# Graph kernel, layer 0: moving edges and summing them, from two stages to interleaved chunks; casts of B move to ScalarE

## The chip, the core and the metric

The kernel runs on one NeuronCore of a Trainium2 chip. A core has five engines that run instruction streams of their own, each in order: PE (TensorE, matmuls), DVE (VectorE), ACT (ScalarE), POOL (GpSimd) and SP (SyncE, which here only starts DMAs). They hand work to each other through semaphores: an instruction can wait until a counter has reached a value. The metric is the device time of one execution in microseconds. All data pass through the on-chip memories SBUF (128 partitions) and PSUM (where matmuls accumulate); DRAM is reached by DMA.

## What is computed

Two layers of a graph network on 12500 nodes of 64 features and 400000 edges (`src`, `dst`), sorted by `dst`. The change touches the first layer, whose sum over edges is

```
row = jnp.concatenate([edge_index[0], loop])
col = jnp.concatenate([edge_index[1], loop])
w = jnp.concatenate([edge_weight, jnp.ones((N,), dtype=x.dtype)])
deg = jax.ops.segment_sum(w, row, num_segments=N)
safe = jnp.where(deg > 0, deg, 1.0)
dinv = jnp.where(deg > 0, safe ** (-0.5), 0.0)
norm_w = dinv[row] * w * dinv[col]
agg = jax.ops.segment_sum(norm_w[:, None] * x[col], row, num_segments=N)
return agg @ W.T + b
...
x = _layernorm(x + _L0_gnn_ref(x, edge_index, edge_weight, L0_gnn_W, L0_gnn_b), axis=-1)
x = _layernorm(x + _L1_gnn_ref(x, edge_index, edge_weight1, L1_gnn_W1, ...
```

`edge_index` is `[src, dst]`, and `loop` adds an edge from every node to itself. So a row of `x` is taken at each edge's `dst` and is added up at its `src`. The edges are sorted by `dst`, which makes the taking local, and the adding up is not. The second layer takes `x` at both ends of an edge, applies a small network to it, sums at `dst` and updates the nodes with gates; the change leaves its work as it is.

## The kernel before

The nodes are cut into 98 windows of 128. Edges are worked on in groups of 640, five tiles of 128; there are 625 groups. The stages run one behind the other, with a barrier between them: small tables and `counts` (degrees, and how many edges of each tile go to which window), then `move_rows`, `sum_moved`, `nodes`, `messages` and `update`. The first layer's sum over edges is in the two middle ones.

`move_rows` (L741) writes a copy of the edges' rows into the DRAM region `moved`, ordered by the window of `src`; each window's part there is padded to a multiple of 640 rows. For each group SP loads the `dst` values and the base places (L781, L782). DVE compares them with the node numbers, which gives the one-hot `dst_hot` (L806), and makes a second one-hot of the source windows, `place_hot` (L816). PE gathers the nodes' rows with 15 matmuls (L835; three bf16 parts of each value), sets a mark (L847) and counts the places (L852, L853); where a group's `dst` values reach into another window, gather and comparison are repeated for it. DVE reads five columns of places and casts them to integers (L793, L799). ACT multiplies the five tiles of rows by the edges' weights and adds the `src` lane as a 65th column (L863, L864). POOL then issues five indirect DMAs, called scatters below, one per tile, each of 128 rows of 65 (L873). There are four row buffers; ACT and DVE wait for the scatters of the group four before.

`sum_moved` (L904) reads `moved` back in 723 groups of 640 rows (L940), each of which belongs to one window, and adds it up by lane. DVE compares the lane column of three tiles with the lane numbers (`lane_hot`, L993). ACT does the other two by a distance and a relu (L961, L954; the relu is one group late). POOL subtracts the high halves from the values (`left`, L948) and DVE subtracts again (L996), so that three bf16 parts stand ready. PE sums a group with 15 matmuls (L1014) and DVE adds the result to the node sums (L985), three groups later. There are eight buffers.

Loops are unrolled by their number of buffers (`over_groups`, L92); a turn begins with loading the window numbers of its groups from a table into registers.

`nodes` (L1033) goes over the windows in 14 batches of seven: it adds the node's own row, multiplies by `W`, normalises and computes for the second layer the tables A and B. DVE cuts B into three bf16 parts (`split_bf16`: cast L699, subtract L700, cast L701, subtract L702).

Of the kernel before, what the change touches and what calls it, by code (L numbers as in the profile page):

```python
# [26 lines left out]
P = 128  # L27
# [4 lines left out]
G = 5  # L32
# [5 lines left out]
NQ = (E + NW * (GE - 1)) // GE + 1  # L38
QP = 6
# [4 lines left out]
S = 4  # L44
LAG = 3
# [8 lines left out]
assert TILES == NG * G == NB * BT and NG == 5 * (NB * BT // 25) and NW % UB == 0 and NQ <= P * QP  # L54
# [78 lines left out]
def program(nc, x, src, dst, w, attr, W, b, W1, b1, W2, b2, W_ih, b_ih, W_hh, b_hh, out, places, table, moved, tile_base, a_dram, x1_dram, x1T_dram, attr9, c_dram, b_dram, rel_table, base_dram):  # L133
    with ExitStack() as ctx:
        def sb(name, shape, dt):
# [5 lines left out]
        window_base = sb("window_base", [P, NW], F32)  # L141
# [3 lines left out]
        upto_bf = sb("upto_bf", [P, P], BF16)  # L145
# [3 lines left out]
        zero_bf = sb("zero_bf", [P, 512], BF16)  # L149
# [8 lines left out]
        q_tab = sb("q_tab", [1, P * QP + LAG], I32)  # L158
# [6 lines left out]
        start_row = sb("start_row", [P, NW], F32)  # L165
# [11 lines left out]

        flat = sums
# [3 lines left out]
        constants(nc, lane_row, node_id, window_base, block_col, ident, before, before_bf, upto_bf, ones_bf, ones, eps, zero_bf)  # L182
# [5 lines left out]
        counts(nc, lane_row, ident, ones_bf, ones, before, tables, src_hi, src_lo, weight, moved, places, tile_base, sums, dinv, start_row, q_tab, attr_in_parts)  # L188
        scaled_nodes(nc, x, xs, dinv, tables, acc, node_id, base_col, base_lane)
        move_rows(nc, dst, lane_row, node_id, before_bf, ones_bf, src_hi, src_lo, weight,  # L190
                  step_tab, tables, tile_base, moved)
        sum_moved(nc, lane_row, ones, q_tab, tables, moved, acc)
        nodes(nc, ident, eps, weight, xs, dinv, acc, W_T, b_b, W1_T, b1_b, tables, a_dram, b_dram, x1_dram, x1T_dram)
        counts_row = tables[0:1, 0:2 * NB_ROWS].bitcast(F32)
        messages(nc, dst, attr9, lane_row, node_id, base_col, base_lane, block_col, ones_bf, ones, src_flat, src_hi, src_lo, weight, dst_f, c_parts, rel_tab, sums, counts_row, tables[:, 2 * NB_ROWS:], a_dram, b_dram)
        update(nc, eps, x1_dram, x1T_dram, sums, counts_row, tables, src_flat, edge_cols[:, :, :].rearrange("p a b -> p (a b)"), W_sums, W_nodes, out)


def constants(nc, lane_row, node_id, window_base, block_col, ident, before, before_bf, upto_bf, ones_bf, ones, eps, zero_bf):
    with ExitStack() as ctx:  # L200
        row_i = ctx.enter_context(nc.sbuf_tensor("row_i", [P, P], I32))
        node_i = ctx.enter_context(nc.sbuf_tensor("node_i", [P, NW], I32))
        base_i = ctx.enter_context(nc.sbuf_tensor("base_i", [P, NW], I32))
        block_i = ctx.enter_context(nc.sbuf_tensor("block_i", [P, KB], I32))
        made = ctx.enter_context(nc.semaphore("iotas_made"))
        lanes = ctx.enter_context(nc.semaphore("lanes_made"))
        block = ctx.enter_context(nc.Block())

        @block.gpsimd
        def _(pool):  # L210
            pool.iota(row_i[:, :], [[1, P]], base=0, channel_multiplier=0)
            pool.iota(node_i[:, :], [[P, NW]], base=0, channel_multiplier=1)
            pool.iota(block_i[:, :], [[C, KB]], base=0, channel_multiplier=0)
            pool.iota(base_i[:, :], [[P, NW]], base=0, channel_multiplier=0).then_inc(made, 1)

        @block.vector
        def _(dve):
# [3 lines left out]
            dve.memset(zero_bf[:, :], 0.0)  # L221
            dve.wait_ge(made, 1)
            dve.tensor_copy(lane_row[:, :], row_i[:, :]).then_inc(lanes, 1)
            dve.tensor_copy(window_base[:, :], base_i[:, :]).then_inc(lanes, 1)
            dve.tensor_copy(block_col[:, :], block_i[:, :])
            dve.tensor_copy(node_id[:, :], node_i[:, :]).then_inc(lanes, 1)
            dve.wait_ge(lanes, 3)
# [4 lines left out]
            dve.tensor_scalar(upto_bf[:, :], lane_row[:, :], lane, None, ALU.is_le)  # L232
# [129 lines left out]
def steps_table(nc, dst, before, node_id, table, rel_table, base_dram, sums, step_tab, rel_tab, base_col, base_lane, q_tab):  # L362

    R = NG // G
    with ExitStack() as ctx:
# [22 lines left out]
        back = ctx.enter_context(nc.semaphore("steps_back"))  # L388
# [3 lines left out]
        def _(sp):  # L392
# [7 lines left out]
            sp.dma_start(step_tab[:, 2:NG + 2], table.unsqueeze(0)).then_inc(back, 16)  # L400
            sp.dma_start(rel_tab[:, :, 2:NG + 2], rel_table.unsqueeze(0)).then_inc(back, 16)
            sp.dma_start(base_col[:, :], base_dram.unsqueeze(0).to_broadcast([P, NG])).then_inc(back, 16)
            sp.wait_ge(back, 48)
# [337 lines left out]
def move_rows(nc, dst, lane_row, node_id, before_bf, ones_bf, src_hi, src_lo, weight,  # L741
# [6 lines left out]
    with ExitStack() as ctx:  # L748
# [37 lines left out]
        def _(dve):  # L786
# [14 lines left out]
            def body(g, s, use, windows):  # L801
# [16 lines left out]
                if not is_first(g):  # L818
                    read_places(*last_of(g, s, use))
# [870 lines left out]
```

## Time and profile before

| | us |
|---|---|
| median of 3 runs | 10790.04 (10789.08 to 10796.65) |
| the profiled execution | 10796.32 |
| its span, first to last instruction | 10794.5 |
| first scatter to last | 1284.3 to 5315.8 |
| sum stage | 5322 to 6407 |
| nodes | 6407 to 6587 |
| messages | 6587 to 10606 |
| update | 10606 to 10794 |

All times are positions in one profiled execution, counted from its first instruction. A row of a timeline gives start, duration, engine, line of the kernel, operation, the tiles written and read with their shape, how often it was repeated, and in brackets how long the engine had been idle and who ended this. "issue" is time in which the engine waited for nothing that the profile shows. The mean granted clock of TensorE is 0.56 of full speed over the span.

### The profile page before, as it was taken

To read this page: it belongs to the slowest core of one execution; us is meant where nothing else is said; L and a number is where in the kernel's file an instruction comes from. 1 tells how busy PE (TensorE), PEld (TensorE's weight loads), DVE (VectorE), ACT (ScalarE), POOL (GpSimd) and SP (SyncE) were. 2 spreads that over 40 slices of the span, in tenths; PEclk is the share of its full clock that TensorE was granted. 3 is DMA by queue.
4 is the path that set the end of the run, shared out by engine and by line. 5 is a ranking of instruction groups with operands and counts; after the bars stand their busy time and mean duration, and the time that the engine had idled before them with its cause. 6 is when DMAs were issued, how large, how long until landed. Compare 5 with 4: busy or idle time off the path is not lost. (4 is left out here: it accounts for less than half of the span.)

```text
span 10794.5 us, 233573 instructions
## 1 busy us (share of the span) xinstructions
PE 7087.0 (66%) x59612; PEld 5782.0 (54%) x59613; DVE 5497.5 (51%) x18239; ACT 3047.6 (28%) x10645; POOL 6776.7 (63%) x7028
## 2 busy tenths in 40 slices
PE   5999433333333333333366667999999999999996
PEld 4888311111222222222255555888888888888885
DVE  5888533333333333333499996444444444444445
ACT  4888311111111111111377751111111111111111
POOL 0000177777777777777655534777777777777774
PEclk9999655555555555555555555555555555555556
DMA  6600222322222223232244443333333333333332
GB/s 232 273 0 0 45 77 77 77 77 78 77 77 77 77 76 77 76 77 77 79 111 111 111 106 109 87 86 86 86 86 86 86 86 86 86 86 86 86 86 59
DMA packets 633927, 950.70 MB, mean 88 GB/s; under 512 B 203757, under 2 KB 388411, under 8 KB 633631
## 3 DMA queue, kind: packets, MB, share of 16 engines
q1 hardware_dynamic: 433884, 640.99, 21.4%
q0 software_dynamic: 200000, 309.20, 10.6%
q8 instruction: 20, 0.33, 0.0%
q14 instruction: 23, 0.19, 0.0%
HBM read 690.48 MB, written 259.09 MB: 88 GB/s over the span
## 5 line engine op out<-in xcount | busy, mean ns | idle before, releaser
L873 POOL DMA_INDIRECT moved<-tables,place x3125 | 3080.1, 986 | 2081.1 <-ACT tables L864 1136.6
L1329 POOL DMA_INDIRECT tables<-a_half,src_i x3125 | 3061.2, 980 | 1145.3 <-issue 947.7
L835 PE MATMUL ps_rows<-tables,dst_hot 128*128 x10830 | 808.3, 240 | 2636.0 <-ACT tables L864 1560.9
L835 PEld LDWEIGHTS ps_rows<-tables,dst_hot 128*128 128x128 bf16 x10830 | 667.8, 125 | 2981.2 <-issue 2937.4
L863 ACT ACTIVATE tables<-ps_rows,edge_cols 128x64 f32<-128x64 f32 x3125 | 709.8, 319 | 3366.4 <-DMA moved<-tables,place 3229.7
L1450 PE MATMUL ps_msum<-tables,src_cols 128*128 128x64 f32 x6250 | 1497.8, 427 | 0.0
L1450 PEld LDWEIGHTS ps_msum<-tables,src_cols 128*128 128x128 f32 x6250 | 1380.3, 329 | 136.6 <-issue 136.6
L1431 ACT ACTIVATE src_cols<-src_cols 128x640 f32<-128x640 f32 x625 | 460.5, 737 | 3502.9 <-DVE src_cols L1354 3486.5
L1354 DVE TENSOR_TENSOR src_cols<-ps_pre,tables 128x640 f32<-128x640 f32 x625 | 515.1, 824 | 1732.0 <-DMA tables<-a_half,src_i 1728.7
L799 DVE CAST place<-place_f 128x5 int32<-128x5 f32 x625 | 110.0, 176 | 2121.6 <-DMA moved<-tables,place 2117.4
L1477 PE MATMUL ps_pre<-b_rows,tables 64*128 64x128 bf16 x9375 | 1110.0, 309 | 0.0
L1477 PEld LDWEIGHTS ps_pre<-b_rows,tables 64*128 64x128 bf16 x9375 | 944.9, 142 | 122.8 <-issue 122.8
L1014 PE MATMUL ps_moved<-tables,lane_hot 128*128 128x64 bf16 x7230 | 667.8, 240 | 415.9 <-DVE sums L985 318.0
L1448 PE MATMUL ps_msum<-tables,ones 128*1 128x64 f32 x6250 | 765.6, 307 | 240.0 <-ACT src_cols L1431 239.3
L675 PE MATMUL ps_degrees<-tables,lo_hot 128*128 128x128 f32 x6250 | 857.7, 284 | 89.0 <-ACT tables L644 89.0
L948 POOL TENSOR_TENSOR tables<-tables 128x320 f32<-128x320 f32 x723 | 586.2, 812 | 497.6 <-DMA tables<-moved 497.4
L644 ACT ACTIVATE tables<-hi_hot,edge_cols 128x98 f32<-128x98 bf16 x3125 | 851.2, 362 | 98.8 <-DVE hi_hot L577 71.1
L1014 PEld LDWEIGHTS ps_moved<-tables,lane_hot 128*128 128x128 bf16 x7230 | 555.9, 127 | 527.9 <-DVE sums L985 408.2
L675 PEld LDWEIGHTS ps_degrees<-tables,lo_hot 128*128 128x128 f32 x6250 | 751.0, 193 | 102.1 <-ACT tables L644 102.1
L1339 DVE TENSOR_SCALAR tables<-lane_row,base_col,edge_cols 128x64 f32<-128x64 bf16 x3125 | 773.8, 331 | 12.1 <-issue 1.8
L1448 PEld LDWEIGHTS ps_msum<-tables,ones 128*1 128x1 f32 x6250 | 602.3, 117 | 273.0 <-issue 271.1
L993 DVE TENSOR_TENSOR lane_hot<-lane_row,tables 128x384 bf16<-128x384 bf16 x723 | 612.0, 846 | 67.5 <-issue 67.5
(227 smaller groups left out, 9458.4 us busy)
## 6 DMA issues: line engine op xcount, KB each, us to landing
dst_rows<-in_dst SPq DMA_DIRECT2D x625, 320.0 KB
tables<-moved SPq DMA_DIRECT2D x723, 162.5 KB, 2.2
moved<-sums SPq DMA_DIRECT2D x180, 650.0 KB, 7.7
m_dst_rows<-in_dst SPq DMA_DIRECT2D x625, 160.0 KB
moved<-tables,place POOLq DMA_INDIRECT x3125
tables<-a_half,src_i POOLq DMA_INDIRECT x3125
b_rows<-b_half SPq DMA_DIRECT2D x625, 48.0 KB
base_rows<-tile_bases SPq DMA_DIRECT2D x625, 2.9 KB
```

Of the source, the lines that this page charges most:

```text
L644: last = act.activation(hi_weight[:, s, j, 0:NW], hi_hot[:, s, j, :], ACT.Copy, scale=cols(weight, g * G + j, 1))
L675: last = pe.matmul(ps[:, 0:P], lo_hot[:, s, j, :], hi_weight[:, s, j, :], start=first and j == 0, stop=last_one and j == G - 1, skip_group ...
L835: last = pe.matmul(ps_rows[:, h, j * D:(j + 1) * D], dst_hot[:, slot, j * P:(j + 1) * P], cols(parts, win * (3 * D) + i * D, D), start=beg ...
L863: act.activation(rows[:, s, j, 0:D], ps_rows[:, s % 2, j * D:(j + 1) * D], ACT.Copy, scale=cols(weight, g * G + j, 1))
L873: pool.indirect_dma_start(out=moved[:, :], out_offset=bass.IndirectOffsetOnAxis(ap=place[:, s, j:j + 1], axis=0), in_=rows[:, s, j, :], in ...
L993: dve.tensor_tensor(hot[:, s, 0:VT, :], lane_row[:, :].unsqueeze(1).to_broadcast([P, VT, P]), split3(rows[:, s, :], G)[:, 0:VT, D:D + 1].t ...
L1014: last = pe.matmul(ps[:, s, 0:D], hot[:, s, j, :], part, start=(i == j == 0), stop=(i == 2 and j == G - 1))
L1329: pool.indirect_dma_start(out=a_rows[:, s, j, :], out_offset=None, in_=a_dram[:, :], in_offset=bass.IndirectOffsetOnAxis(ap=src_i[:, s, j: ...
L1339: last = dve.tensor_scalar(node_hot[:, slot, j, :], lane_row[:, 0:C], start, cols(dst_f, g * G + j, 1), ALU.add, ALU.is_equal)
L1448: pe.matmul(ps_sum[0:1, slot, C:2 * C], ones[:, 0:1], node_hot[:, slot, j, :], start=(j == 0), stop=(j == G - 1))
L1450: last = pe.matmul(ps_sum[:, slot, 0:C], hidden[:, h if slot == 2 else slot, j, :], node_hot[:, slot, j, :], start=(j == 0), stop=(j == G ...
L1477: last = pe.matmul(ps_pre[:, h, j * HD:(j + 1) * HD], dst_hot[:, slot, j * P:(j + 1) * P], b_rows[:, b_slot, i * HD:(i + 1) * HD], start=F ...
```

## The change

The edges are cut into five chunks of 125 groups (`KC`). Each chunk has its own region in `moved` with its own padding, so that 1125 groups of 640 rows are summed instead of 723. `move_rows` and `sum_moved` become one function, `move_and_sum`, in which every engine follows `over_turns`: a turn moves five groups of chunk c and sums nine groups of chunk c - 1, two behind each of the first four moves and one behind the fifth. In the first turn of a chunk all nine sums stand behind the five moves. Chunk 0 is only moved, and a last round only sums. SP loads nothing of a chunk back before all of its scatters have landed.

Row buffers for the moves are five instead of four, for groups read back nine instead of eight; `dst_hot` and `place_hot` have one buffer for the main path, the tiles between the steps of a sum three. `left` moves from POOL to DVE. DVE makes two of the five one-hot tiles of a sum and ACT three; ACT's relu follows its own distances instead of coming a group late. Sums are added six groups later instead of three. The clearing of the node sums moves into the first group's work on DVE. In `counts` the chained additions over 25 blocks become five chains side by side of 5 steps, tables are made for five chunks, and `moved` is cleared by 282 DMAs instead of 183. In `nodes` the two casts of B go to ACT, and DVE begins the next batch's sum between them. Some unused constants and semaphores go.

```diff
-QP = 6
+KC = 5
+BR = NB // KC
+MOVES = 5
+SUMS = 9
+TURNS = NG // (KC * MOVES)
+RC = TURNS * SUMS
+NQ = KC * RC
+QP = 2
...
+def over_turns(eng, move, add, settle=None, load=None):
+
+
+    for c in range(KC + 1):
+        def turn(i, apart):
+            loaded = load(c, i) if load else None
+            for k in range(MOVES):
+                if c < KC:
+                    move(i + c * TURNS, k, loaded)
+                if c and not apart:
+                    for t in range(2 * k, min(2 * k + 2, SUMS)):
+                        add(i + (c - 1) * TURNS, t, loaded)
+                if c < KC and settle:
+                    settle(i + c * TURNS, k)
+            if c and apart:
+                for t in range(SUMS):
+                    add(i + (c - 1) * TURNS, t, loaded)
+        turn(0, True)
+        with eng.Fori(1, TURNS) as i:
+            turn(i, False)
...
+    VT = 2
+    RB = 3
+    SB = 3
...
+            def add(turn, t, _):
+                q = turn * SUMS + t
+                if isinstance(turn, int) and t == 0:
+
+                    for k in range(MOVES):
+                        sp.wait_ge(scattered[k], 16 * G * (turn + TURNS))
+
+                wait(sp, summed, q - (SUMS - 1))
+                sp.dma_start(back[:, t, :], moved[bass.ds(q * GE, GE), :].rearrange("(p r) c -> p (r c)", p=P)).then_inc(back_in[t], 16)
+            over_turns(sp, move, add)
...
+            def add(turn, t, loaded):
+                q = turn * SUMS + t
+                s = t % SB
+                dve.wait_ge(back_in[t], turn * 16 + 16)
+
+                wait(dve, summed, q - (SB - 1))
+                dve.tensor_tensor(hot[:, s, 0:VT, :], lane_row[:, :].unsqueeze(1).to_broadcast([P, VT, P]),
+                                  split3(back[:, t, :], G)[:, 0:VT, D:D + 1].to_broadcast([P, VT, P]), ALU.is_equal)
+                dve.tensor_tensor(split3(left[:, s, :], G), split3(back[:, t, :], G)[:, :, 0:D], high_rows(t), ALU.subtract).then_inc(left_made, 1)
+                if not (isinstance(q, int) and q < LAG):
+                    keep(q - LAG, (t - LAG) % SUMS, loaded[1][t])
+                dve.wait_ge(left_made, q + 1)
+                dve.tensor_tensor(rest[:, s, :], left[:, s, :], high_halves(left[:, s, :]), ALU.subtract).then_inc(lane_made, 1)
...
+            def move(turn, k, _):
+                g = turn * MOVES + k
                 act.wait_ge(gathered, g + 1)
 
-                wait(act, scattered[s], use * (16 * G))
+                wait(act, scattered[k], turn * (16 * G))
                 for j in range(G):
...
+            def add(turn, t, _):
+                q, s = turn * SUMS + t, t % SB
+                act.wait_ge(back_in[t], turn * 16 + 16)
+
+                wait(act, near_made, q - (SB - 1))
+                for j in range(VT, G):
+                    last = act.activation(away[:, s, j - VT, :], lane_row[:, :], ACT.Abs,
+                                          bias=back[:, t, j * ROW + D:j * ROW + D + 1], scale=-1.0)
+                last.then_inc(away_made, 1)
+                act.wait_ge(away_made, q + 1)
+
+                wait(act, summed, q - (SB - 1))
+                act.activation(hot[:, s, VT:, :], away[:, s, :, :], ACT.Relu, bias=ones[:, 0:1], scale=-1.0).then_inc(near_made, 1)
+            over_turns(act, move, add)
...
-            pool.tensor_tensor(split3(left[:, s, :], G), split3(rows[:, s, :], G)[:, :, 0:D], high_rows(s), ALU.subtract).then_inc(left_made, 1)
...
+            def cut_b(m, i):
+                s = m % 2
+                act.wait_ge((b_read, rest_made)[i], m + 1)
+
+                wait(act, stored[s], m // 2 * 80)
+                act.activation(b_out[:, s, :, i, :], (b_f, b_rest)[i][:, :, :], ACT.Copy).then_inc(b_cut, 1)
...
             for m in range(NU):
                 normalise(m)
                 if m > 0:
-                    split_b(m - 1)
+                    read_b(m - 1)
+                if m + 2 < NU:
+                    gather_up(m + 2)
+                if m > 0:
+                    first_rest(m - 1)
                 if m + 2 < NU:
                     aggregate(m + 2)
```

What the order of instructions is on ACT, at a sum before (the first rows of its loop; each row is a line of the kernel, an operation, the tile written and those read, and the semaphores waited for; ISA and REGISTER_ALU rows are addresses and waits):

```order
L961 ACTIVATE lanes_away<-lane_row,tables 128x128 [waits moved_in1]
L961 ACTIVATE lanes_away<-lane_row,tables 128x128
L954 ACTIVATE lane_hot<-lanes_away,ones 128x256 [waits away_made]
L961 ACTIVATE lanes_away<-lane_row,tables 128x128 [waits moved_in2]
L961 ACTIVATE lanes_away<-lane_row,tables 128x128
```

and in a turn after, from the end of a move's copies (L974) through a sum:

```order
L974 ACTIVATE tables<-src_cols 128x5
L978 ISA
L67 ISA [waits moved_in0]
L982 ACTIVATE tables<-lane_row,tables 128x128 [waits act_hot_made]
L982 ACTIVATE tables<-lane_row,tables 128x128 x2
L985 REGISTER_ALU
L988 ACTIVATE lane_hot<-tables,ones 128x384 [waits rows_summed,away_made]
L67 REGISTER_ALU [waits moved_in1]
```

The sums' distances and relu (L982, L988) now stand behind the copies of a move, and the relu behind its own distances.

On PE, before, a move ends with the places (L853) and the next move's gather (L835) follows at once; after, the sums (L961) of the chunk before stand in between:

```order
L944 MATMUL ps_rows<-ones_bf 128x1
L946 ISA
L948 MATMUL ps_place<-base_rows,ones_bf 128x490 [waits place_hot_made,dst_rows_in0]
L949 MATMUL ps_place<-place_hot,before_bf 128x490
L953 ISA
L67 REGISTER_ALU [waits act_hot_made,lane_hot_made]
L961 MATMUL ps_moved<-tables,lane_hot 128x64 [waits sums_added]
```

The gather of the next group stands behind these sums and so behind ACT's relu (`act_hot_made`).

On DVE a sum before:

```order
L993 TENSOR_TENSOR lane_hot<-lane_row,tables 128x384 [waits moved_in0]
L995 REGISTER_ALU
L996 TENSOR_TENSOR rows_rest<-tables 128x320 [waits left_made]
L981 REGISTER_ALU
L60 REGISTER_ALU [waits rows_summed]
L985 ISA [waits sums_added]
L985 TENSOR_TENSOR sums<-sums,ps_moved 128x64
```

and after, behind the second one-hot of a move (L871):

```order
L871 TENSOR_TENSOR place_hot<-lane_row,src_cols 128x490
L899 ISA
L67 REGISTER_ALU [waits moved_in0]
L902 TENSOR_TENSOR lane_hot<-lane_row,tables 128x256 [waits rows_summed]
L904 TENSOR_TENSOR tables<-tables 128x320
L67 REGISTER_ALU
L894 ISA [waits sums_added]
L894 TENSOR_TENSOR sums<-sums,ps_moved 128x64
L907 REGISTER_ALU
L908 TENSOR_TENSOR rows_rest<-tables 128x320 [waits left_made]
```

One more tensor_tensor (L904, `left`) stands in each sum, and all of them now stand among the moves.

## Rows read from the trace of the kernel before

**Rows 1.** Stages: window, its us, each engine's busy us (instructions), TensorE clock, DMA.

```profile
1284.00:5316.00 4032.00, 1455.91 (x12669) 825.68 (x12669) 1483.55 (x8207) 768.85 (x3740) 3079.29 (x3125) 0.50 0.29 77
5322.00:6407.00 1085.00, 706.05 (x10845) 594.33 (x10845) 1016.90 (x2169) 787.20 (x2169) 586.24 (x723) 0.50 0.43 111
6407.00:6587.00 180.00, 100.45 (x504) 76.79 (x504) 164.49 (x410) 33.59 (x102) 0.00 (x0) 0.59 0.43 126
```

**Rows 2.** All scatters, L873: duration ns min/median/max, first and last start.

```profile
L873 POOL DMA_INDIRECT moved<-tables,place x3125: 954/958/1469, 1284.3 to 5315.8; - x196
```

**Rows 3.** Waits: engine, tile, line <- releaser: us in total, times, longest us.

```profile
ACT tables L863 <- DMA moved<-tables,place: 3229.7, 619, 8.2
...
POOL moved L873 <- issue: 942.1, 3090, 0.3
```

**Rows 4.** Timeline, move stage: start, us, engine, line, operation, [idle before <- releaser].

```profile
3004.96 0.96 POOL L873 DMA_INDIRECT moved<-tables,place  x1 [0.30 <-issue]
...
3005.28 1.14 ACT L863 ACTIVATE tables<-ps_rows,edge_cols 128x64 f32<-128x64 f32 x5 [6.77 <-DMA moved<-tables,place]
...
3006.28 0.23 ACT L864 ACTIVATE tables<-src_cols 128x5 f32 x1
3007.30 0.55 DVE L806 TENSOR_SCALAR dst_hot<-dst_rows,node_id 128x640 bf16<-128x640 int32 x1 [1.94 <-issue]
3007.48 1.20 POOL L873 DMA_INDIRECT moved<-tables,place  x1 [0.31 <-issue]
3007.86 0.67 DVE L816 TENSOR_TENSOR place_hot<-lane_row,src_cols 128x490 bf16<-128x490 bf16 x1
...
3008.19 1.12 PE L835 MATMUL ps_rows<-tables,dst_hot 128*128 x15 [7.05 <-DVE dst_hot L806]
...
3019.08 1.39 POOL L873 DMA_INDIRECT moved<-tables,place  x1 [0.30 <-issue]
```

**Rows 5.** Timeline, start of the sum stage, ACT and DVE.

```profile
5321.93 5.29 DVE L987 MEMSET sums<- 128x6272 f32 x1 [28.90 <-issue]
...
5324.09 0.49 ACT L954 ACTIVATE lane_hot<-lanes_away,ones 128x256 bf16<-128x256 bf16 x1
5324.48 0.68 ACT L961 ACTIVATE lanes_away<-lane_row,tables 128x128 bf16<-128x128 bf16 x2
...
5325.07 0.49 ACT L954 ACTIVATE lane_hot<-lanes_away,ones 128x256 bf16<-128x256 bf16 x1
...
5331.39 0.55 DVE L993 TENSOR_TENSOR lane_hot<-lane_row,tables 128x384 bf16<-128x384 bf16 x1
...
5331.86 0.48 DVE L996 TENSOR_TENSOR rows_rest<-tables 128x320 bf16<-128x320 f32 x1
...
5332.26 0.21 DVE L985 TENSOR_TENSOR sums<-sums,ps_moved 128x64 f32 x1
...
5332.40 0.55 DVE L993 TENSOR_TENSOR lane_hot<-lane_row,tables 128x384 bf16<-128x384 bf16 x1
```

**Rows 6.** Timeline, start of the move stage, before any scatter.

```profile
1279.45 0.67 DVE L816 TENSOR_TENSOR place_hot<-lane_row,src_cols 128x490 bf16<-128x490 bf16 x1
```

**Rows 7.** Timeline, middle of the sum stage, DVE and PE.

```profile
6000.46 0.94 DVE L993 TENSOR_TENSOR lane_hot<-lane_row,tables 128x384 bf16<-128x384 bf16 x1
...
6001.93 0.28 PE L1014 MATMUL ps_moved<-tables,lane_hot 128*128 128x64 bf16 x2 [0.42 <-DVE sums L985]
...
6002.67 0.24 PE L1014 MATMUL ps_moved<-rows_rest,lane_hot 128*128 128x64 bf16 x1
```

**Rows 8.** Costliest groups, the gather of the moves: busy us, mean ns | idle before.

```profile
L835 PE MATMUL ps_rows<-tables,dst_hot 128*128 x10830 | 808.3, 240 | 2636.0 <-ACT tables L864 1560.9
```

**Rows 9.** Timeline, nodes, DVE and ACT.

```profile
6486.45 1.09 DVE L699 CAST tables<-edge_cols 128x896 bf16<-128x896 f32 x1
...
6486.45 0.98 ACT L1158 ACTIVATE tables<-ps_ab 128x512 f32<-128x512 f32 x2 [1.79 <-DVE edge_cols L1126]
...
6487.57 1.09 DVE L700 TENSOR_TENSOR edge_cols<-edge_cols,tables 128x896 f32<-128x896 f32 x1
```

More of the change, by code:

```diff
@@ L44 @@
 S = 4
-LAG = 3
+LAG = 6
 NCOL = 4
@@ new lines, in keep @@
+            def keep(q, t, win):
+                wait(dve, added, q)
+                here = cols(acc, win * D, D)
+                dve.tensor_tensor(here, here, sum_at(t), ALU.add).then_inc(added, 1)
+            def add(turn, t, loaded):
[10 more added lines that the diff above has]
+                dve.tensor_tensor(rest[:, s, :], left[:, s, :], high_halves(left[:, s, :]), ALU.subtract).then_inc(lane_made, 1)
@@ L823, in _ @@
+            over_turns(dve, move, add, settle, load)
+            dve.load(q_regs[0:LAG], q_tab[0:1, bass.ds(NQ, LAG)])
+            dve.wait_ge(summed, NQ)
+            for i in range(LAG):
+                keep(NQ - LAG + i, (i - LAG) % SUMS, dve.snap(q_regs[i]).with_bounds(min_val=0, max_val=NW - 1))
         @block.tensor
         def _(pe):
-            pe_regs = [pe.alloc_register(f"move_pe{i}") for i in range(4)]
+            pe_regs = [pe.alloc_register(f"move_pe{i}") for i in range(MOVES)]
@@ L826, in _, with load, move @@
             pe.sem_inc(extra_done, 1)
-            def body(g, h, use, windows):
+            def load(c, i):
+                return load_windows(pe, step_tab, pe_regs, (i + c * TURNS) * MOVES) if c < KC else None
+            def move(turn, k, loaded):
+                windows = loaded[k]
+                g, h = turn * MOVES + k, k % RB
                 wait(pe, rows_ready, g - 1)
@@ new lines, in add @@
+            def add(turn, t, _):
+                q, s = turn * SUMS + t, t % SB
+                pe.wait_ge(lane_made, q + 1)
+                pe.wait_ge(near_made, q + 1)
+                if t % 3 == 0:
+                    wait(pe, added, q - LAG)
+                for j in range(G):
+                    pieces = high_rows(t)[:, j, :], high_halves(left[:, s, :])[:, j * D:(j + 1) * D], rest[:, s, j * D:(j + 1) * D]
+                    for i, piece in enumerate(pieces):
+                        last = pe.matmul(sum_at(t), hot[:, s, j, :], piece, start=(i == j == 0), stop=(i == 2 and j == G - 1))
+                last.then_inc(summed, 1)
@@ L884, in load_windows @@
+            with pool.Fori(0, NG // MOVES) as i:
+                turn(i)
+            for k in range(MOVES):
+                pool.wait_ge(scattered[k], 16 * G * (NG // MOVES))
+def load_windows(eng, step_tab, regs, g0):
+    eng.load(regs, step_tab[0:1, bass.ds(g0 + 2, len(regs))])
     got = []
-    for r in regs[0:count + 2]:
+    for r in regs:
         v = eng.snap(r).with_bounds(min_val=0, max_val=(1 << 30) - 1)
```

487 lines of the change are left out of this document (214 added, 273 removed).

## The prediction, made before the changed kernel was run

> **What bounds the kernel now.** I read the table by stage first, then the waits, then the timeline inside each stage. In the move stage [rows 1] POOL is busy 3079 of 4032 us; PE, DVE and ACT fill 36%, 37% and 19%. The busy share of POOL understates it: between two scatters lies 0.30 us of issue, so its 3125 scatters [rows 2] come every (5315.8 - 1284.3) / 3124 = 1.290 us, and 3125 x 1.290 is the whole stage. The waits say the same [rows 3]: ACT waited 3229.7 us for scatters to free a row buffer, whereas POOL's own wait is issue and nothing else. POOL sets the pace. An undisturbed scatter takes 0.96 us and 0.30 of issue, 1.26 (at 3004.96) [rows 4].
>
> The sum stage that follows (1085 us, [rows 1]) is DVE's: 1016.9 us busy, POOL and ACT little over half and PE two thirds. It uses the engines that idle in the move stage, so putting it beside the moves is worth up to 1085 us, if POOL keeps its pace. From the first scatter at 1284.3 to the last sum (the stage boundary at 6407) the two take 5123 us. In nodes DVE is busy 164.5 of 180 us.
>
> **The change part by part.** After it, the stage has three pieces: chunk 0 moves alone, four chunks move while the one before is summed (100 turns of 5 move groups and 9 sum groups), the last chunk is summed alone.
>
> Chunk 0: 625 scatters x 1.290 = 806.5 us. The clearing of the sums, 5.3 us [rows 5], now stands in DVE's first group and I count it in full.
>
> Tail: 225 sum groups. DVE makes two of five one-hot tiles instead of three, ACT three instead of two, and `left` goes from POOL to DVE. ACT's price: a step between two distances is 0.295 us (two, from 5324.48 to 5325.07, take 0.59), the `near` step after them 0.39 for two tiles, so 0.49 for three [rows 5]. Before, `near` came one group late and its wait for the distances cost nothing; now it follows its own, so the last distance counts in full: 2 x 0.295 + 0.39 + 0.06 allowed for the signal + 0.49 = 1.54 us. DVE: the one-hot step of 0.47 for three tiles shrinks to 0.34 for two, `left` has the width of the rest, 0.40, then 0.14 for the add and 0.40 for the rest [rows 5] = 1.28 us. ACT is last: 225 x 1.54 = 347 us, and 7 us for the last scatters to land and the first load to come back. So 806.5 + 5.3 + 347 + 7 = 1166, plus 100 turns of t us each. The whole prediction hangs on t, and three engines bid for it.
>
> *POOL*: 25 scatters per turn; at 1.290 that is 32.3 us. POOL loses `left`, which never ran beside scatters anyway. But 27 more tensor_tensors run on DVE in a turn (one-hot, `left`, rest, nine times each), and scatters beside DVE's work lengthen: 1.20 us beside L806 and L816 and 1.39 beside an L816, against 0.96 [rows 4]. How often, the average tells: 1.290 against 1.26 is 0.03 x 25 = 0.75 us per five pairs of L806 and L816, 0.15 a pair. Lower bound: nothing more, 32.3. Upper bound: each of the 27 costs as much as a pair, 32.3 + 4.1 = 36.4. By busy time (0.75 us for five pairs of 0.55 + 0.67, that is 0.12 per us; the 27 are 9 x (0.40 + 0.48 + 0.48) = 12 us) it is 32.3 + 1.5 = 33.8, which I take, since a chance meeting goes by time.
>
> The L816 at 3007.86 ran wholly inside a scatter and took 0.67 us [rows 4]; before the first scatter it took 0.67 too [rows 6]. So DVE was not held up by a scatter here.
>
> The Trainium skill (SBUF — State Buffer, "Who interferes with whom") says that a DVE instruction with two SBUF inputs contends with a GpSimd instruction that reads SBUF, that the one issued first holds the shared port pair, and that issue order decides who blocks. By that rule in full each of DVE's 32 tensor_tensors and a scatter would exclude each other, so that a turn came to an estimated 25 x 0.96 + 12 + 5 x 0.67 = 39.4 us or more, 10750 us and up, where rival 3 begins; the longer scatters agree with it, the L816 of 0.67 us inside a scatter does not.
>
> *DVE*: 5 x 1483.55/625 = 11.9 us of moves [rows 1], 9 x 1.28 = 11.5 of sums, 1.94 us idle before 3007.30 at the start of a turn, while it loads its windows [rows 4], 0.4 for a second table, about 1 in waits: 26.7. DVE has 7 us to spare, if its instructions keep their lengths.
>
> *The PE and ACT loop*: this is what the new order adds. Each engine works in order. On PE the gather of group k+1 stands behind the two sums placed after group k; these wait for ACT's `near`, which stand behind ACT's five copies of group k, which wait for gather k. Nobody works ahead across that ring. Its length: gather 1.12 + 0.06 [rows 4], ACT's copies and the column from 3005.28 to 3006.51, 1.23 [rows 4], two sums on ACT 2 x 1.54 + 0.06, signal 0.06, PE's 15 matmuls from 6001.93 to the end of the last after 6002.67, 0.79 [rows 7]: 6.40 us, and 4.80 for the fifth group, which has one sum. A turn: 4 x 6.40 + 4.80 = 30.4. The 10830 matmuls of the gather are 722 gathers of 15 for 625 groups [rows 8], so 0.155 extra ones a group, 0.8 us a turn; the turn's start adds the 1.94 us and up to 0.85 for the second table: 33.1 to 34.
>
> So two bids lie near 34 with five row buffers between them. Two chains of equal length that hand over to each other do not run at the mean of either: a late gather is made up only while POOL still has rows. I add 0.8 us to the higher of the two and take **t = 34.8**. That estimate has no row of its own; its bounds are 34 and the 36.4 above.
>
> Stage: 1166 + 100 x 34.8 = 4646 us against 5123, a gain of 477.
>
> Nodes: two of B's four cutting steps leave DVE, each 1.12 us from start to start (L699 to L700) [rows 9], 2.24 per iteration. ACT's cast takes their place in the chain; by its copy of 2 x 512 columns in 0.98 us it is about 0.87 for 896. DVE now does work of the next group while it waits, but has about 0.7 us left uncovered per iteration by my reading of the order. Over 13 iterations 13 x (2.24 - 0.7) = 20 us; bounds 0 (all uncovered) and 29 (none).
>
> Counts: 25 chained additions become five wider ones, tables are built for five chunks, 99 more zeroing transfers. These lie on no path, since the stores of zeros end well inside the counting; the small steps I put at 0 within 5 us either way. Messages and update lose a semaphore or two: 0.
>
> Sum: 10796.3 (the profiled execution) - 477 - 20 = 10299.5. That execution was 6.3 us above the median of 10790.04, so I say 10294 us, and T = 10294 + 100 (t - 34.8) for the rivals.
>
> **The rivals.**
> 1. POOL alone sets the pace, t 32.3 to 34: the ring overlaps better than my order of it (ACT can do distances while PE gathers). At 32.3: 10044 us. For it: POOL had no wait but issue for 3000 scatters. Against: the ring's sum.
> 2. DVE pays instead of POOL. In the sum stage the one-hot took 0.94 beside POOL's subtract [rows 7] against 0.55 without [rows 5]. If all 27 new tensor_tensors pay that 0.39, DVE needs 26.7 + 10.5 = 37.2, and T = 10534. For it: that row. Against: it was beside a tensor_tensor on POOL, not beside scatters, and L816 does not stretch beside those.
> 3. Slower: scatter issue is the mechanism. If nearly every scatter meets a tensor_tensor, one costs 1.20 + 0.30 = 1.50 to 1.39 + 0.30 = 1.69 us, t = 37.5 to 42.3, at 1.6 t is 40, T = 10814. It turns slower from t = 39.8, that is 1.59 a scatter, a gain in the tail and nodes included. Against: DVE's tensor_tensors would fill 15 of 34 us, so that nearly every scatter would have to start under one.
> 4. The overlap does not come about. SP waits for all scatters of a chunk before it loads any of it back, and 1125 sum groups at 1.54 cost 1733 us where 723 took 1085, so without overlap it would be some 650 us slower. But this wait comes once per chunk, in a turn whose five moves are ahead of it.
>
> **How the numbers follow.** Chances: forecast, t 34 to 36.4 (10214 to 10454), 0.56; rival 1 0.17; rival 2 (t 36.4 to 38.5) 0.17; rival 3 0.07; rival 4 and the rest 0.03. The range 10130 to 10585 is t from 33.2 to 37.7, all of the forecast and more than half of each of rivals 1 and 2: about 8 in 10. A measurement of this kernel can tell about 0.2%, 22 us, from no change. Faster by more than that: the first three and part of the rest, 0.92; same 0.01; slower 0.07.
>
> **What would show it.** In the profile after: scatters of the overlapped stretch 1.36 to 1.42 us apart; POOL's idle time before a scatter split between issue and ACT's L974; ACT L973 waiting for gathers, PE L961 waiting for `near`. If POOL waits only for issue, rival 1 holds; if L902, L904 and L908 are much over 0.4 to 0.5 us, rival 2; if the mean scatter is over 1.25 us long, rival 3. The tail should take about 350 us with ACT near full, nodes about 160. A mistake in the order of the ring, or waits at the four chunk boundaries, would make the prediction wrong.

## The result, and the profile after

The changed kernel takes 10464.54 us (10460.96 to 10466.71, four runs) against 10789.94 before: a ratio of 0.969, 95% interval 0.968 to 0.970. It is faster by some 325 us, inside the predicted range of 10130 to 10585, but 170 us above the 10294 that I named. The profiled execution has a span of 10464.9 us, 329.6 less than before. By stages, from the timelines (first scatter, start of the 626th, end of the last scatter, last add of a sum, first gather of the second layer):

| | predicted, us | measured, us |
|---|---|---|
| chunk 0 alone | 811.8 | 811.2 |
| 100 overlapped turns | 3480 (34.8 each) | 3606 (36.06 each) |
| tail, with the 7 us for the way back | 354 | 376 |
| nodes, to the first gather | 160 | 162.6 |
| messages and update, against before | 0 | 16 more |

The table by stage of the changed kernel, to be held against [rows 1] (the columns are the same: length, then PE, PEld, DVE, ACT and POOL busy, granted clock, DMA share, GB/s):

```profile
1285.00:2096.00 811.00, 284.07 (x2382) 156.29 (x2382) 316.36 (x1681) 157.93 (x768) 615.87 (x625) 0.50 0.30 77
2096.00:5703.00 3607.00, 1897.87 (x23805) 1359.35 (x23805) 2367.59 (x10123) 1946.64 (x6576) 2500.87 (x2501) 0.51 0.45 110
5703.00:6079.00 376.00, 220.58 (x3375) 185.55 (x3375) 289.47 (x906) 335.64 (x900) 0.00 (x0) 0.50 0.39 100
6079.00:6242.00 163.00, 106.93 (x504) 77.28 (x504) 132.68 (x381) 58.08 (x130) 0.32 (x1) 0.52 0.53 140
```

The second line is the overlapped stretch. POOL is busy 2500.9 of 3607 us there, 69%, where it was 76% in [rows 1]: no engine is near full, and POOL has become less busy, not more. So something else than work sets the pace. Its scatters (duration ns min/median/max, first and last start; then what its idle time before them ended on):

```profile
L999 POOL DMA_INDIRECT moved<-tables,place x3125: 952/959/1455, 1285.3 to 5701.4; - x196
...
  issue: 2009.8, 2873
  DVE place L885: 418.8, 241
  ACT tables L974: 3.4, 11
```

They are hardly longer than before, 2500.87/2501 = 1.000 us against 615.87/625 = 0.985 us in chunk 0, so 0.4 us a turn and not the 1.5 us that my sum gave them. Of its 2009.8 us on issue, 1131.6 lie before the first scatter. But POOL waits 418.8 us for places that DVE has not made yet (L885), and hardly for ACT's rows (L974). The list of waits says who is late upstream (us in total, times, longest us, over the whole stage):

```profile
ACT tables L973 <- PE ps_rows L944: 1790.0, 504, 128.3
...
PE ps_rows L932 <- DVE dst_hot L861: 1088.7, 237, 91.6
PE ps_moved L961 <- ACT lane_hot L988: 972.9, 714, 7.4
```

`near` is ACT's part of a sum's one-hot, the relu of L988. By the ring I mean the circle of the prediction: the gather on PE, ACT's copies, ACT's distances and `near`, PE's sums, and the next gather. Each engine in it waits for its neighbour: ACT for the gather, PE for DVE's one-hot and for ACT's `near`. In [rows 3] ACT waited 3229.7 us for scatters. One round of the ring inside a turn, gather to gather:

```profile
4246.29 0.99 PE L932 MATMUL ps_rows<-tables,dst_hot 128*128 x15
...
4247.42 1.14 ACT L973 ACTIVATE tables<-ps_rows,edge_cols 128x64 f32<-128x64 f32 x5 [2.05 <-PE ps_rows L944]
...
4248.52 1.00 ACT L982 ACTIVATE tables<-lane_row,tables 128x128 bf16<-128x128 bf16 x3
...
4249.55 0.61 ACT L988 ACTIVATE lane_hot<-tables,ones 128x384 bf16<-128x384 bf16 x1
...
4251.07 0.61 ACT L988 ACTIVATE lane_hot<-tables,ones 128x384 bf16<-128x384 bf16 x1
...
4251.92 0.29 PE L961 MATMUL ps_moved<-tables,lane_hot 128*128 128x64 bf16 x2 [0.65 <-DVE sums L894]
...
4252.71 0.99 PE L932 MATMUL ps_rows<-tables,dst_hot 128*128 x15
```

From 4246.29 to 4252.71 are 6.42 us; the prediction's sum was 6.40. Gather, copies, distances, `near`, sums, gather: nobody works ahead. (At 4251.92 the last to come was an add on DVE, 0.05 us behind `near`; over the whole stage `near` ended 714 waits before PE's sums, DVE's adds 207.) At the end of the turn:

```profile
4265.97 0.99 PE L932 MATMUL ps_rows<-tables,dst_hot 128*128 x15
...
4269.06 0.17 DVE L885 CAST place<-place_f 128x5 int32<-128x5 f32 x1
...
4274.66 0.55 DVE L861 TENSOR_SCALAR dst_hot<-tables,node_id 128x640 bf16<-128x640 int32 x1 [5.43 <-issue]
...
4275.55 1.17 PE L932 MATMUL ps_rows<-tables,dst_hot 128*128 x15 [4.60 <-DVE dst_hot L861]
```

```profile
4244.53 1.33 POOL L999 DMA_INDIRECT moved<-tables,place  x1 [2.47 <-DVE place L885]
```

Here the round takes 9.58 us, from 4265.97 to 4275.55, and it does not go through ACT: gather, places, DVE's reading of the places up to the cast that ends at 4269.23, 5.43 us of DVE on "issue", its first one-hot of the next turn, and PE's gather, which idled 4.60 us behind it. POOL runs dry behind such a place (2.47 us, the row at 4244.53 of the turn before). The idle time of DVE in the three turns before was

```profile
4167.08 0.55 DVE L861 TENSOR_SCALAR dst_hot<-tables,node_id 128x640 bf16<-128x640 int32 x1 [6.05 <-issue]
...
4203.78 0.55 DVE L861 TENSOR_SCALAR dst_hot<-tables,node_id 128x640 bf16<-128x640 int32 x1 [6.05 <-issue]
...
4238.61 0.78 DVE L861 TENSOR_SCALAR dst_hot<-tables,node_id 128x640 bf16<-128x640 int32 x1 [4.19 <-issue]
```

so that the four have a mean of 5.43. What DVE does in this time is to load registers, five for the moves and 15 for the sums. The longer load is in the list of the line that loads the windows of the sums, and of the line that does it in the kernel before (L977), ns min/median/max:

```profile
L853 DVEq TENSOR_LOAD <-q_tab x125: 1543/3437/3554, 2067.3 to 6062.1; - x125
```

```profile
L977 DVEq TENSOR_LOAD <-q_tab x92: 822/1293/1310, 5327.3 to 6405.3; - x92
```

A load of 15 registers takes 3.44 us, one of eleven took 1.29. In order of time its durations go 1.55, 3.48, 3.48, 3.46, 1.55, 3.44, 3.50, 3.47, 1.59 and so on: one in four is short. A turn's entries start 9 words, 36 bytes, behind the last turn's, so that every fourth start is a multiple of 16 bytes away from the first. POOL's turns show the same beat: in chunk 3 they last 35.0, 36.2, 36.7, 36.7, 34.9, 36.3, 36.8, 36.7 us, from the second turn on.

### The profile page after: what moved, and what is told of

Read it like the earlier page. It is cut to its first block and busy times, and to the rows that moved or that the text cites. A ratio compares the mean times of both kernels' runs of the same rounds, so it can differ in the third digit from the quotient of the medians.

```text
span 10464.9 us, 252582 instructions
## 1 busy us (share of the span) xinstructions
PE 7337.2 (70%) x65650; PEld 6063.6 (58%) x65651; DVE 5917.6 (57%) x20529; ACT 3955.1 (38%) x13004; POOL 6244.1 (60%) x6304
## 5 line engine op out<-in xcount | busy, mean ns | idle before, releaser
L999 POOL DMA_INDIRECT moved<-tables,place x3125 | 3116.7, 997 | 2432.0 <-issue 2009.8
L961 PE MATMUL ps_moved<-tables,lane_hot 128*128 128x64 bf16 x11250 | 1024.8, 239 | 1382.9 <-ACT lane_hot L988 972.9
L961 PEld LDWEIGHTS ps_moved<-tables,lane_hot 128*128 128x128 bf16 x11250 | 867.1, 126 | 1697.5 <-issue 1406.4
L932 PE MATMUL ps_rows<-tables,dst_hot 128*128 x10830 | 742.1, 241 | 1099.7 <-DVE dst_hot L861 1088.7
L932 PEld LDWEIGHTS ps_rows<-tables,dst_hot 128*128 128x128 bf16 x10830 | 644.5, 128 | 1201.8 <-issue 1183.9
L982 ACT ACTIVATE tables<-lane_row,tables 128x128 bf16<-128x128 bf16 x3375 | 1105.2, 400 | 12.0 <-DMA tables<-moved 12.0
L879 DVE CUSTOM_DVE_ANT_0 junk<-ps_place,place_hot 128x98 f32<-128x98 f32 x3125 | 611.0, 255 | 867.5 <-PE ps_place L949 867.5
L961 PE MATMUL ps_moved<-rows_rest,lane_hot 128*128 128x64 bf16 x5625 | 988.9, 241 | 0.0
```

Source lines behind the costliest of these rows:

```text
L932: last = pe.matmul(ps_rows[:, h, j * D:(j + 1) * D], dst_hot[:, slot, j * P:(j + 1) * P], cols(parts, win * (3 * D) + i * D, D), start=beg ...
L961: last = pe.matmul(sum_at(t), hot[:, s, j, :], piece, start=(i == j == 0), stop=(i == 2 and j == G - 1))
L982: last = act.activation(away[:, s, j - VT, :], lane_row[:, :], ACT.Abs, bias=back[:, t, j * ROW + D:j * ROW + D + 1], scale=-1.0)
L999: pool.indirect_dma_start(out=moved[:, :], out_offset=bass.IndirectOffsetOnAxis(ap=place[:, k, j:j + 1], axis=0), in_=rows[:, k, j, :], in ...
```

## The experiments

My theory after this: two things hold the overlapped turns at 36.06 us, the ring through PE and ACT, and the loads at the start of each turn, which stand between the last gather of a turn and the first of the next. The rival: scatters that meet DVE's tensor_tensors, or DVE itself, set the pace.

**ACT's order.** In `over_turns`, for ACT alone, a group's two sums come ahead of the move's copies:

```diff
-                if c < KC:
+                if c < KC and not sums_first:
                     move(i + c * TURNS, k, loaded)
                 if c and not apart:
                     for t in range(2 * k, min(2 * k + 2, SUMS)):
                         add(i + (c - 1) * TURNS, t, loaded)
+                if c < KC and sums_first:
+                    move(i + c * TURNS, k, loaded)
...
-            over_turns(act, move, add)
+            over_turns(act, move, add, sums_first=True)
```

> Only ACT's order changes: in a turn its two sums stand ahead of the copies of the move, so PE's sums no longer wait for work that stands behind the gather before them. Theory (the ring of gather, ACT's copies, ACT's distances and relu, PE's sums and the next gather sets the overlapped turns, 36.06 us each): the ring opens and POOL is next, 25 scatters of 1.302 us = 32.6 us a turn, so about 346 us less, 10118 us (10090 to 10200). Rival (scatters that meet DVE's new tensor_tensors, or DVE itself, set the pace): the order on ACT matters to neither, within 15 us of 10464.

It takes 10127.85 us, ratio 0.938 (0.936 to 0.939). The turn is 32.75 us long. The wait of PE for `near`, 972.9 us before, and POOL's for places:

```profile
PE ps_moved L963 <- ACT lane_hot L990: 30.9, 42, 7.4
```

```profile
  issue: 2032.2, 2960
  DVE place L887: 39.0, 113
```

Both are all but gone, 30.9 and 39.0 us. POOL's scatters of the overlapped stretch last 2511.99/2500 = 1.005 us, from

```profile
2097.00:5372.00 3275.00, 1907.11 (x23805) 1419.68 (x23805) 2340.76 (x10123) 1948.53 (x6576) 2511.99 (x2500) 0.52 0.46 121
```

and with the 0.30 us between them 25 make 32.6 us, which is the turn but for 0.1. POOL sets it alone. (The round at a turn's end still holds the loads; it is covered because the four others have become shorter, 5.0 to 5.4 us in the mean from gather to gather.) The rival has fallen: with the same tensor_tensors on DVE and the same scatters, an order on ACT gave 332 us in the overlapped stretch (3606 to 3275).

**The table's layout.** The windows of the sums are laid out in rows of 16 words, one row per turn; the DMAs that fill the table change with it, and everything else is as in the changed kernel:

```diff
-        q_tab = sb("q_tab", [1, NQ + LAG], I32)
+        q_tab = sb("q_tab", [1, (TURNS * KC + 1) * 16], I32)
...
-                    dve.load(q_regs, q_tab[0:1, bass.ds((i + (c - 1) * TURNS) * SUMS, SUMS + LAG)])
+                    dve.load(q_regs, q_tab[0:1, bass.ds((i + (c - 1) * TURNS) * 16, SUMS + LAG)])
```

> The table of the sums' windows is laid out in rows of 16 words, one per turn, so that each load of 15 registers starts on 64 bytes; nothing else changes. In the trace of the changed kernel that load took 1.55 us in every fourth turn, where its start is a multiple of 16 bytes, and 3.45 in the others. Theory (the load stands in the ring at each turn's start): 0.75 x 1.9 = 1.43 us less a turn, 143 us over 100 turns and 0 to 35 in the tail: 10285 to 10325 us. Rival (the load is covered, since POOL has rows in its buffers while DVE loads): under 20 us less.

It takes 10294.12 us, ratio 0.953 (0.952 to 0.955). All loads are short now,

```profile
L858 DVEq TENSOR_LOAD <-q_tab x125: 1527/1547/1632, 2070.2 to 5891.6; - x125
```

the turn is 34.62 us (3462 for 100), 1.44 us shorter where 1.43 were expected, and the tail 350 us instead of 376:

```profile
2099.00:5561.00 3462.00, 1897.23 (x23805) 1359.73 (x23805) 2368.52 (x10123) 1944.76 (x6576) 2502.95 (x2500) 0.51 0.48 115
5561.00:5911.00 350.00, 216.75 (x3375) 186.08 (x3375) 291.95 (x906) 335.67 (x900) 0.00 (x0) 0.50 0.41 107
```

So the loads count in every turn, at full price, and they account for the tail's excess too.

**Less work for ACT.** DVE makes three of the five tiles again:

```diff
-    VT = 2
+    VT = 3
```

> DVE makes three of the five one-hot tiles of a sum again and ACT two. Theory (the ring with ACT in it sets the turn): each sum's share of the ring falls by about 0.39 us, 3.5 us a turn, and POOL's 32.6 us takes over at once, so 300 to 345 us less; in the tail DVE's 1.41 us a sum takes the place of ACT's 1.61, 45 us less: 10075 to 10150 us. Rival (DVE's tensor_tensors set the pace, by themselves or through POOL): 0.13 us more on DVE for each of 9 sums, 1.2 us a turn: 10585 us.

It takes 10271.8 us, ratio 0.951 (0.950 to 0.953): faster, as the ring has it, but only by 193 us where 300 to 345 and more from the tail were expected. The turn is 33.88 us and the tail 406. POOL's wait for places is gone here too (41.8 us), so POOL sets the turn; but its scatters have become longer. The lines on POOL's scatters in section 5 of the page, over the whole stage, in the changed kernel, with ACT's order changed, and here (busy us, mean ns):

```profile
L999 POOL DMA_INDIRECT moved<-tables,place x3125 | 3116.7, 997 | 2432.0 <-issue 2009.8
```

```profile
L1001 POOL DMA_INDIRECT moved<-tables,place x3125 | 3130.4, 1002 | 2087.0 <-issue 2032.2
```

```profile
L999 POOL DMA_INDIRECT moved<-tables,place x3125 | 3241.8, 1037 | 2088.7 <-issue 2037.5
```

In the overlapped stretch the mean is 2625.36/2500 = 1.050 us (with 0.30 us each 33.8 us a turn),

```profile
2098.00:5486.00 3388.00, 1882.35 (x23805) 1350.63 (x23805) 2471.43 (x10123) 1589.77 (x5676) 2625.36 (x2500) 0.52 0.48 117
5486.00:5892.00 406.00, 220.77 (x3375) 185.43 (x3375) 319.51 (x906) 248.09 (x675) 0.00 (x0) 0.50 0.35 92
```

against 1.005. With the one-hot of 384 columns instead of 256 POOL pays 1.1 us a turn more, though all 27 tensor_tensors of the change together cost it only 25 x (1.005 - 0.985) = 0.5. ACT's share and the times at which DVE works changed too, so that this is no price of the one-hot alone. In the tail ACT fell to 248 of 406 us and DVE, at 319.5 busy and with its loads, took over; I had put DVE at 1.41 us a sum without the loads at the starts of turns: 9 x 1.41 + 3.5 = 16.2 us a turn, 25 turns of which are the 406.

**More work for DVE.** To price the meetings, the order of a1 with `left` made twice, once into a spare tile:

```diff
+                dve.tensor_tensor(split3(spill[:, :], G), split3(back[:, t, :], G)[:, :, 0:D], high_rows(t), ALU.subtract)
                 dve.tensor_tensor(split3(left[:, s, :], G), split3(back[:, t, :], G)[:, :, 0:D], high_rows(t), ALU.subtract).then_inc(left_made, 1)
```

> As a1_act_first, with the subtraction left made twice on DVE (once into a spare tile): 9 more tensor_tensors of 0.48 us a turn beside the scatters. By the price of the prediction's sum (0.12 us of POOL per us of DVE's work) a turn grows by 0.5 us, by its upper bound (0.15 us for each) by 1.35 us; by what the changed kernel shows (a scatter is 0.014 us longer beside 27 of them) by 0.1 us. If a tensor_tensor and a scatter exclude each other, the mean scatter grows from 1.005 us to over 1.15 and the turn from 32.75 to over 36 us. DVE's own work stays under the turn.

A single run: 10363.8 us, the turn 34.09 us, 1.34 more than with the one `left`, and the tail 467. The page's line:

```profile
L1003 POOL DMA_INDIRECT moved<-tables,place x3125 | 3250.6, 1040 | 2102.1 <-issue 2046.8
```

It hits the upper bound, 0.15 us for each. The 27 tensor_tensors of the change cost 0.5 us a turn, the next nine 1.3. Price by time and price by count both fail, and what decides the price stays open. It is paid by some scatters and not by all: the median of the 3125 is 0.96 us here as in the changed kernel, though the mean is 1.040.

```profile
L1003 POOL DMA_INDIRECT moved<-tables,place x3125: 952/958/1452, 1282.2 to 5503.9; - x196
```

Full exclusion, 36 us, is ruled out.

**The loads once more, with the ring open.** ACT's order and the layout together:

> ACT's order of a1_act_first and the aligned table of a2_align together. Theory (in a1 POOL sets the overlapped turns, so the load is hidden there and counts in the tail alone): the overlapped turns stay at 32.6 to 32.8 us, the tail falls from 376 to 350 us as in a2, 27 us less than a1_act_first: 10101 us. Rival (the load still counts in every turn): 1.4 us a turn more, 140 us and 27 us less than a1, about 9960 us.

10095.14 us, ratio 0.935 (0.934 to 0.937). The turn stays at 32.76 us and the tail is 349.7: with the ring open the load is covered in the overlapped turns and counts in the tail alone.

**The tail.** In addition ACT's `near` one sum late, as before the change:

```diff
                 last.then_inc(away_made, 1)
-                act.wait_ge(away_made, q + 1)
-
-                wait(act, summed, q - (SB - 1))
-                act.activation(hot[:, s, VT:, :], away[:, s, :, :], ACT.Relu, bias=ones[:, 0:1], scale=-1.0).then_inc(near_made, 1)
+                if not (isinstance(turn, int) and turn % TURNS == 0 and t == 0):
+                    near(q - 1, (t - 1) % SUMS % SB)
```

> As b1_first_align, and ACT's relu (near) follows the distances of the next sum again, one sum late, as in the kernel before. Theory: in the tail ACT needs 3 x 0.295 + 0.49 = 1.38 us a sum instead of 1.54, 225 x 0.16 = 36 us less, and the overlapped turns, which POOL sets, stay: 10065 us. Rival (DVE with its load at each turn's start sets the tail: (9 x 1.28 + 3.5)/9 = 1.67): no change, 10101 us.

10089.71 us, ratio 0.935 (0.933 to 0.936). The tail fell from 349.7 to 343.3 us, 6 where 36 were expected: the rival's reading was nearer. A turn of the tail is now 343.3/25 = 13.7 us, of which DVE's nine sums are 9 x 1.28 = 11.5 and the load and what stands around it the rest; ACT had been later than DVE by little.

**The casts of B.** `nodes` as before, the rest as in the changed kernel:

> The stage of the nodes is again that of the kernel before (casts of B on DVE), the rest is the changed kernel. Theory: the casts on ACT gave what the two traces differ by in this stage, 17 us, so 10482 us, and the 16 us that messages and update took longer stay. Rival: the casts gave nothing and something else shortened the stage: 10464 us; or the 16 us belong to the casts: below 10470 us.

10502.42 us, ratio 0.973 (0.971 to 0.974). The two kernels' tables by stage for this stretch, the changed kernel's being the last line of its table above:

```profile
6079.00:6259.00 180.00, 100.34 (x504) 76.74 (x504) 163.17 (x406) 33.58 (x102) 1.14 (x2) 0.59 0.48 127
```

The stage, from the last add to the first gather, is 179.9 us instead of 162.6, as long as before the change (179.7): the casts on ACT are worth 17 us, of 20 predicted. DVE's busy time in it falls from 163 to 133 us. The total is 20 us above the 10482 that this gave. The rest lies in the message stage, 4051.6 us in this execution against 4029.8 in the changed kernel's; why is not shown.

**Messages and update.** The changed kernel's trace has something there that the one before has not, one gather of 23.81 us while DVE clears 2 x 12608 columns:

```profile
6241.68 0.98 POOL L1367 DMA_INDIRECT tables<-a_half,src_i  x1 [539.29 <-ACT src_i L1457]
...
6244.23 23.81 POOL L1367 DMA_INDIRECT tables<-a_half,src_i  x1 [0.30 <-issue]
...
6256.31 10.56 DVE L1419 MEMSET sums<- 128x12608 f32 x1 [2.58 <-issue]
...
6268.34 0.94 POOL L1367 DMA_INDIRECT tables<-a_half,src_i  x1 [0.30 <-issue]
```

Three more kernels, a single run each, with a part of that stage put back: all of it (on top of b1), PE's wait (for a signal behind the clearing instead of for the two counters), and POOL's own counter.

> As b1_first_align, with the second layer's message stage as it stands in the kernel before (its own counter for POOL's waits, a separate signal that the sums are cleared). If this code is why one gather there takes 23.8 us in the changed kernel and the stage 4030 instead of 4020 us, the long gather is gone and the stage is at 4020; if not, the gather stays at 23.8 us.

```diff
             dve.wait_ge(index_f, 1)
+            dve.engine_nop().then_inc(cleared, 1)
...
-            pe.wait_ge(index_f, 1)
-            pe.wait_ge(kept, 1)
+            pe.wait_ge(cleared, 1)
```

> The changed kernel, in whose message stage PE waits for the separate signal that DVE gives behind its two clearings, as in the kernel before, instead of for the two counters themselves. If PE's waits are why one gather takes 23.8 us there, it is gone and the stage falls from 4030 to about 4020 us; if not, it stays.

```diff
+        passed = sem("messages_passed")
```

> The changed kernel, in whose message stage POOL counts its waits on a semaphore of its own again, as in the kernel before, instead of on the one shared with the moves. If the shared one is why one gather takes 23.8 us there, it is gone and the stage falls from 4030 to about 4020 us; if not, it stays.

The long gather is gone in the first two (10100.83 and 10460.5 us) and stands in the third (10455.38 us), so PE's wait brings it. But it costs nothing that can be seen: the message stage, from the first gather to the last, took 4025.0 us without it in the second and 4025.1 with it in the third. Over all traces of kernels with the change that stage lies between 4021 and 4034 us (4052 in the one with the old `nodes`), and update, from the last gather on, between 189 and 194; the one trace before has 4018.9 and 188.3. The 16 us are no term of the change that I can name; they stay open.

**All together.** ACT's order, the layout, the late `near` and the old message stage:

> All that helped: ACT's sums ahead of the move's copies, the aligned table, the relu one sum late, and the message stage as it stands before. Theory: the parts add up, 10090 us of b2_near_late less 9 us of the long gather: 10081 us (10070 to 10095), a ratio of about 0.934 to the kernel before. Rival (the 9 us are spread of this stage between executions): 10090 us.

10095.45 us (10090.53 to 10100.66, five runs), ratio 0.9347 (0.933 to 0.936): not faster than b2_near_late, which lacks the old message stage; so the rival had it. About 0.935 of the time before, and 0.965 of the changed kernel's, is what the chunks give on this chip with two small repairs.

## Why the prediction came out as it did

**The mechanism held inside the turn.** Sums hide behind moves; POOL's 25 scatters are a floor (32.7 us a turn, reached in five runs); the ring through PE and ACT is above that floor and sets the turn. Its round inside a turn was 6.40 by sum and 6.42 in the trace. Chunk 0 (811.8 predicted, 811.2 measured) and nodes (a gain of 20 and 17) were right too. Two of the signs that I had named did not come: the scatters were 36.06/25 = 1.44 us apart, not 1.36 to 1.42, and POOL waited for DVE's places (418.8 us) and not for ACT's L974 (3.4). Both point at the step that failed.

**The step that failed is the turn's start.** I took 1.94 us from the row at 3007.30 [rows 4], where DVE loads six registers for four groups, and allowed 0.85 for the second table: 2.79 us. It took 5.43 in the mean of the four turns above, 4.19 in the one with the short load of 15 registers and 5.43 to 6.05 in the others. The path was wrong as well. I put this time on top of the ring through ACT, 4.80 + 2.79 = 7.59 us for the turn's last round, but that round goes through DVE: 3.26 us from the gather to the cast's end, 5.43 of loads, 0.89 to the next gather, 9.58 in all. With these 2.0 us more, the 34.0 of my ring becomes 36.0; 36.06 was measured. a2 takes 1.44 us of it back and so shows the load at its price.

The same load is the tail's miss, 22 us. I had ACT last there, with 9 x 1.54 = 13.9 us a turn; DVE, with some 11.5 for nine sums and the load, was last: 376/25 = 15.0. With the load aligned the tail was 350, and 354 was predicted.

The trace of the kernel before had the cause in it, and I missed it. PE's loads of four registers there start 8 bytes apart, and in order of time they take 0.33 and 1.0 us by turns; DVE's loads of six all start 16 bytes apart and took 0.81, so that my 1.94 held a load of the short kind (ns min/median/max):

```profile
L883 PEldq TENSOR_LOAD <-step_tab x313: 327/780/1074, 1275.4 to 5276.9; - x157
L883 DVEq TENSOR_LOAD <-step_tab x157: 759/811/1070, 1275.2 to 5280.7; - x157
```

The Trainium skill has a figure for such loads (Runtime: NRT & Kernel Launch, "Instruction fetch mechanics"): about 200 ns for each register, in bulk too; the page speaks of loads from HBM, and these read a table in SBUF. By that figure, as an estimate, 15 registers are 3.0 us, and a sum with it in place of the 0.85 would have come to 36 us a turn. The traces have 0.23 us each where the start is off 16 bytes and 0.10 where it is on it: near the page's figure in the first case, half of it in the second.

**Luck.** The coupling of two chains of equal length, 0.8 us, had no ground: POOL's chain was 32.6 us, 3.5 below the ring, and was simply covered. It made up by chance for a part of what the turn's start lacked. The forecast's own bounds, 34 to 36.4 us a turn, hold the 36.06 by chance too, since the upper one was POOL's, and POOL did not set the turn. POOL's price for meetings, 1.5 us a turn, was 0.4, and cost the sum nothing. I scaled the mean excess of five pairs by busy time; a4_vt3 and b4_twice_left show that this price has no such scale (0.5 us for 27 instructions, 1.3 for nine more). (The sum before the last line is 10299.3, not 10299.5; nothing hangs on it.)

**The rivals.** The first, POOL alone at 32.3 to 34, is what a1_act_first gives, once the ring is opened, not what the change gave. The second, DVE's instructions stretched beside scatters, did not happen: `left` keeps its length (below, ns min/median/max), and the medians of L902 and L908 are 0.42 and 0.48 us. The third, every scatter longer, did not happen: 1.000 us, not 1.29 (the 1.59 from which it would be slower, less 0.30). Nor did the fourth. Chunk boundaries cost little, one turn of 40 to 41 us instead of 36 in three of the four chunks.

```profile
L904 DVE TENSOR_TENSOR tables<-tables x1125: 473/483/489, 2100.7 to 6074.7; 128x320 f32<-128x320 f32 x188
```

By the Trainium skill's rule on the shared ports (SBUF — State Buffer, "Who interferes with whom") a DVE instruction with two SBUF inputs contends with a GpSimd instruction that reads SBUF, and the port pair that they share is an exclusive lock. The traces show no full exclusion: `left`, with two SBUF inputs, is not stretched by scatters, and scatters are longer in the mean with more such instructions (1.005 us, and 1.053 with nine more), far below the 1.15 us that b4_twice_left's expectation put for it.

## What to carry to other kernels

When two streams of work are interleaved on engines that each run in order, look for the ring: an instruction that waits for a neighbour, behind which stands what that neighbour waits for next. Opening it by order alone, work that depends on nothing new ahead of work that does, was worth as much as the whole change (337 us and 325). And price a loop's start by its register loads: their number, and whether each starts on 16 bytes.

## What the runs showed of the hardware that I had not expected

A load of 15 registers from SBUF took 1.55 us from a multiple of 16 bytes behind the table's start and 3.44 from elsewhere; the loads of eleven in the kernel before, every 32 bytes, all took about 1.3. Five registers, for the moves of the changed kernel, took 0.6 us in one turn of four and 1.2 in the others (ns min/median/max):

```profile
L1010 DVEq TENSOR_LOAD <-step_tab x125: 589/1195/1434, 1275.9 to 5658.9; - x125
```

Scatters issued by POOL lengthen in the mean with what DVE runs, from 0.985 us beside the moves alone to 1.000 and 1.005 with 27 tensor_tensors more a turn, and 1.05 with 36 more, or with 27 of which nine are half as wide again. And one gather of 23.81 us beside two clearings came and went with PE's way of waiting, at no cost to the stage.
